# VectorE's root and normalisation moved into the next tile, weights asked for at another point, and a fill moved, in a graph and expert kernel

## What was changed

VectorE's loop body now takes the first low part of a tile, the root of the tile before, the second low part, and the normalisation of the tile before; after the loop the last tile is finished. GpSimd's scaling waits for the normalisation in its new place, and VectorE for GpSimd's multiplication before it writes y_norm again. SyncE asks for w1 after the first-layer products of the expert's last tile, but still behind the load of w2, and for b2, gamma and beta where w1 was asked for. ScalarE does one small Gelu ahead of the loop. At the start GpSimd's fill of `exact` waits for `lohi_ready`, and ScalarE makes four groups of masks, not three, ahead of the turned tiles.

```diff
@@ -278,6 +278,7 @@
                 pool.iota(extra_i[:, 1, :, :], pattern=[[0, EXTRA // NW], [1, NW]], base=0, channel_multiplier=0)
                 pool.iota(limit_i[:, 1:2], pattern=[[0, 1]], base=WN - 1, channel_multiplier=WN).then_inc(consts, 1)
                 pool.memset(hot_lo[:, EC:ECP, :], 0.0).then_inc(consts, 1)
+                pool.wait_ge(lohi_ready, 1)
                 pool.memset(exact[:, :, :], 0.0).then_inc(consts, 1)
 
             @block.vector
@@ -549,11 +550,11 @@
                                    bias=1.0, scale=-1.0).then_inc(lo_ready, 1)
 
                 act.wait_ge(rows_ready, 2)
-                for k in range(3):
+                for k in range(4):
                     low_hots(k)
                 for t in range(TT):
                     take_tile(act, ps_t, st, t, xnT_ready, xnT_turned)
-                for k in range(3, EC // LB):
+                for k in range(4, EC // LB):
                     low_hots(k)
 
                 def take_h(m):
@@ -636,6 +637,8 @@
         def load_w1(sp, e, b):
             sp.dma_start(w1_sb[:, b, :, :], w1[bass.ds(e, 1)].rearrange("e (c p) f -> p (e c) f", p=P)
                          ).then_inc(w1_in[b], 16)
+
+        def load_affine(sp, e, b):
             for i, v in enumerate((b2, gamma, beta)):
                 sp.dma_start(affine[:, b, i, :], v[bass.ds(e, 1)].rearrange("e d -> (e d)").partition_broadcast(P)
                              ).then_inc(affine_in[b], 16)
@@ -702,10 +705,12 @@
                     sp.dma_start(gb[:, :], gate_b.partition_broadcast(P)).then_inc(loaded, 16)
                     sp.dma_start(b1_rows[:, :], b1.rearrange("e (f p) -> (e f) p", p=P)).then_inc(loaded, 16)
                     load_w1(sp, 0, 0)
+                    load_affine(sp, 0, 0)
                     load_w2(sp, 0)
                     sp.wait_ge(xn_ready, TT)
                     sp.dma_start(xn_dram.rearrange("(t p) d -> p t d", p=P), st.xn[:, :, :]).then_inc(xn_stored, 16)
                     load_w1(sp, 1, 1)
+                    load_affine(sp, 1, 1)
                     sp.wait_ge(xn_stored, 16)
                     for b in range(2):
                         sp.wait_ge(w1_in[b], 16)
@@ -903,8 +908,10 @@
                             sp.wait_ge(w2_ready, (e + 2) * W2Q)
                             load_w2(sp, e + 2)
 
+                            sp.wait_ge(h_done, (before + tiles) * 2)
+                            load_w1(sp, e + 2, b)
                             sp.wait_ge(y_ready, before + tiles + 1)
-                            load_w1(sp, e + 2, b)
+                            load_affine(sp, e + 2, b)
 
                     _, n, before = expert(sp, EX // 2 - 1, 1)
                     sp.wait_ge(zeros_ready, 1)
@@ -930,11 +937,11 @@
                         gather()
 
                         pool.wait_ge(affine_in[b], (pair + 1) * 48)
-                        pool.wait_ge(y_normed, g + 1)
+                        pool.wait_ge(y_normed, g + 2)
                         pool.wait_ge(y_stored, (g + 1) * 16)
                         pool.tensor_tensor(y_out[:, :], y_norm[:, :], affine[:, b, 1, :], ALU.mult
                                            ).then_inc(y_scaled, 1)
-                        pool.wait_ge(y_scaled, g + 1)
+                        pool.wait_ge(y_scaled, g + 3)
                         pool.tensor_tensor(y_out[:, :], y_out[:, :], affine[:, b, 2, :], ALU.add
                                            ).then_inc(y_ready, 1)
                         pool.wait_ge(y_ready, g + 2)
@@ -1006,6 +1013,7 @@
                             act.activation(w2_hl[:, b, 0, part, :], w2_sb[:, part, :], ACT.Copy).then_inc(w2_high, 1)
 
                     act.nop().then_inc(h_taken, 2)
+                    act.activation(hT[:, 0, 0:1], st.ones[:, 0:1], ACT.Gelu)
                     take_rows(0)
                     split_w2(1, 0)
                     with act.Fori(0, EX // 2) as pair:
@@ -1048,22 +1056,41 @@
                     split_w2(1, 0)
                     dve.nop().then_inc(y_taken, 1)
                     dve.nop().then_inc(y_done, 1)
+                    dve.nop().then_inc(y_scaled, 2)
+
+                    def take_low(g, i):
+                        dve.wait_ge(h_high, g * 2 + (i + 1))
+                        half = slice(i * 4, i * 4 + 4)
+                        dve.tensor_tensor(hT_hl[:, 1, half, :], hT[:, half, :], hT_hl[:, 0, half, :].bitcast(F32),
+                                          ALU.subtract).then_inc(hT_ready, 1)
+
+                    def root_of_last(step):
+                        rsqrt_steps(dve, step, rs[:, 0:1], mean[:, 1:2], LN_EPS, rs[:, 1:2], rs[:, 2:3])
+
+                    def norm_last(g):
+                        dve.wait_ge(y_scaled, g + 1)
+                        dve.tensor_scalar(y_norm[:, :], y[:, :], mean[:, 0:1], rs[:, 0:1],
+                                          ALU.subtract, ALU.mult).then_inc(y_normed, 1)
+
+                    first_step = kit.dve_chain.on(dve)
+                    dve.memset(mean[:, :], 0.0)
+                    dve.memset(rs[:, :], 0.0)
+                    first_step(dve.memset(y[:, :], 0.0))
                     with dve.Fori(0, EX // 2) as pair:
                         this = None
                         for b in range(2):
                             this = e, tiles, before = expert(dve, pair, b, this)
                             with dve.Fori(0, tiles) as j:
                                 g = (before + j).with_bounds(min_val=0, max_val=MAXT - 1)
-                                for i in range(2):
-                                    dve.wait_ge(h_high, g * 2 + (i + 1))
-                                    half = slice(i * 4, i * 4 + 4)
-                                    dve.tensor_tensor(hT_hl[:, 1, half, :], hT[:, half, :],
-                                                      hT_hl[:, 0, half, :].bitcast(F32), ALU.subtract
-                                                      ).then_inc(hT_ready, 1)
+                                step = LoopChain(dve, own, g * STEPS)
+                                take_low(g, 0)
+                                root_of_last(step)
+                                take_low(g, 1)
+                                norm_last(g)
                                 with dve.If(dve.value_load(first[0:1, bass.ds(g, 1)], min_val=0, max_val=1)):
                                     split_w2(e + 2, 1 - b)
-                                step = LoopChain(dve, own, g * STEPS)
                                 dve.wait_ge(affine_in[b], (pair + 1) * 48)
+                                dve.wait_ge(y_normed, g + 1)
                                 dve.wait_ge(y_done, g + 2)
                                 ins = dve.tensor_tensor(y[:, :], ps_y[:, :], affine[:, b, 0, :], ALU.add)
                                 ins.then_inc(y_taken, 1)
@@ -1071,12 +1098,10 @@
                                 step(dve.bn_stats(stat[:, :], y[:, :]))
                                 dve.memset(rs[:, 0:1], 0.0)
                                 step(dve.bn_aggr(mean[:, :], stat[:, :]))
-                                rsqrt_steps(dve, step, rs[:, 0:1], mean[:, 1:2], LN_EPS, rs[:, 1:2], rs[:, 2:3])
-                                dve.wait_ge(y_ready, g + 1)
-                                dve.tensor_scalar(y_norm[:, :], y[:, :], mean[:, 0:1], rs[:, 0:1],
-                                                  ALU.subtract, ALU.mult).then_inc(y_normed, 1)
-                                dve.wait_ge(y_normed, g + 1)
                                 assert step.n == STEPS
+                    _, n, last = expert(dve, EX // 2 - 1, 1)
+                    root_of_last(LoopChain(dve, own, (last + n) * STEPS))
+                    norm_last(last + n)
 
         with ExitStack() as ctx:
             sem = lambda n: kit.sem(ctx, n)
```

## What the kernel has to compute

```python
scores = xf @ gate_w + gate_b
topk_s, topk_i = jax.lax.top_k(scores, 2)
comb = (one_hot(topk_i, 16) * softmax(topk_s)[..., None]).sum(1)
for eid in range(16):
    h = gelu(xf @ w1[eid] + b1[eid])            # 512 -> 1024
    y = h @ w2[eid] + b2[eid]                   # 1024 -> 512
    mu, var = y.mean(-1), y.var(-1)
    y = (y - mu) / sqrt(var + 1e-5) * gamma[eid] + beta[eid]
    out = out + comb[:, eid] * y
```

## Where the time went without the edit

| | |
|---|---|
| median of 3 runs | 1268.98 us (1264.48 to 1272.15) |
| the profiled execution | 1267.96 us, its span 1266.3 us |
| TensorE busy | 1014.9 us, 80% |
| VectorE, ScalarE, GpSimd busy | 619.8, 480.2, 213.8 us |
| the loop over experts | about 218 to 588 us of the span |
| TensorE busy between 230 and 590 us | 324.23 us, granted clock 0.97 |
| DMA between 230 and 590 us | busy share 0.69, 235 GB/s |
| gather of a tile's rows, median from issue to landing | 6.1 us |
| a load of w1 or w2 (2048 KB), median | 9.4 us |

### One profiled run, no edit

One profiled execution on the slowest core, in us unless ns is written; L12 is line 12 of the kernel. 1 busy time (PEld: TensorE's weight loads), 2 busy tenths in 40 slices (PEclk: granted clock), 3 DMA queues, 4 the chain that ended last, 5 costly groups with the idle time before them and its releaser, 6 DMA issues. The chain is left out here.

```text
span 1266.3 us, 18109 instructions
## 1 busy us (share of the span) xinstructions
PE 1014.9 (80%) x5496; PEld 793.8 (63%) x5497; DVE 619.8 (49%) x1441; ACT 480.2 (38%) x895; POOL 213.8 (17%) x270
## 2 busy tenths in 40 slices
PE   1887973899998989984098969969996998935699
PEld 0334542788887878883087757857785786733464
DVE  8785746645555565652744633333233332226225
ACT  3974511543544545541122233233233332213443
POOL 3000000122332213223300012013202310221000
PEclk9898985989998999998589989989998999977999
DMA  3002045676669596772611244434433432343031
GB/s 112 1 2 116 17 160 175 222 286 197 190 205 332 193 330 232 230 261 84 186 46 72 79 154 101 109 117 115 92 107 107 120 78 81 69 130 137 23 120 58
DMA packets 73702, 172.59 MB, mean 136 GB/s; under 512 B 6816, under 2 KB 7216, under 8 KB 73136
## 3 DMA queue, kind: packets, MB, share of 16 engines
q1 hardware_dynamic: 59744, 134.13, 31.2%
q0 software_dynamic: 10304, 31.22, 9.6%
q10 hardware_dynamic: 3600, 6.56, 1.4%
HBM read 139.61 MB, written 32.28 MB: 136 GB/s over the span
## 5 line engine op out<-in xcount | busy, mean ns | idle before, releaser
L978 PE MATMUL ps_h<-rowsT,w_sb 128*128 128x128 f32 x1536 | 188.2, 287 | 19.5 <-DMA w_sb<-in_L_ffn_w 18.5
L978 PEld LDWEIGHTS ps_h<-rowsT,w_sb 128*128 128x128 f32 x1536 | 186.8, 203 | 24.0 <-issue 22.5
L102 PE MATMUL ps_y<-w_hl,hT_hl 128*128 128x512 f32 x576 | 141.9, 403 | 11.4 <-DVE hT_hl L1060 11.1
L102 PEld LDWEIGHTS ps_y<-w_hl,hT_hl 128*128 128x128 f32 x576 | 107.6, 190 | 39.4 <-DVE hT_hl L1060 15.4
L102 PE MATMUL ps_f<-w_hl,meanT 128*128 128x512 f32 x384 | 95.7, 400 | 2.5 <-DVEq L1659 2.5
L102 PE MATMUL ps_f<-w_hl,xnT 128*128 128x512 f32 x384 | 92.3, 390 | 0.0
L1021 ACT ACTIVATE hT<-ps_h,b1T 128x128 f32<-128x128 f32 x192 | 54.7, 368 | 91.2 <-PE ps_h L978 91.1
L1060 DVE TENSOR_TENSOR hT_hl<-hT,hT_hl 128x512 fp32r<-128x512 f32 x48 | 44.0, 917 | 89.4 <-ACT hT_hl L1026 87.8
L102 PEld LDWEIGHTS ps_f<-w_hl,meanT 128*128 128x128 f32 x384 | 74.0, 194 | 18.3 <-issue 2.7
L1045 DVE TENSOR_TENSOR w_hl<-w_sb,w_hl 128x1024 fp32r<-128x1024 f32 x64 | 74.1, 1221 | 21.6 <-ACT w_hl L1006 21.6
L102 PEld LDWEIGHTS ps_f<-w_hl,xnT 128*128 128x128 f32 x384 | 72.1, 188 | 14.9
(11 more groups left out here) (362 smaller groups left out, 1590.4 us busy)
## 6 DMA issues: line engine op xcount, KB each, us to landing
w_sb<-in_L_ffn_w SPq DMA_DIRECT2D x32, 2048.0 KB, 9.6
h_dram<-h SPq DMA_DIRECT2D x32, 257.0 KB, 3.2
x<-in_L_gnn_Wl SPq DMA_DIRECT2D x8, 1024.0 KB, 5.6
x<-in_L_gnn_Wr SPq DMA_DIRECT2D x8, 1024.0 KB, 5.3
f_sb<-in_L_ffn_f SPq DMA_DIRECT2D x2, 4096.0 KB, 14.4
y_dram<-y_out ACTq DMA_DIRECT2D x25, 256.0 KB, 5.4
count_dram<-count_rows SPq DMA_DIRECT2D x8, 512.0 KB, 2.7
affine<-in_L_ffn_b SPq DMA_DIRECT2D x16, 256.0 KB, 9.4
```

Source lines behind the costliest of these rows:

```text
L102: ins = pe.matmul(ps, left(a, i), right(b, i), start=start and u == 0, stop=stop and u == len(terms) - 1, **kw)
L978: ins = pe.matmul(ps_h[:, f, :], w1_sb[:, b, c, f * P:(f + 1) * P], rowsT[:, c, :], start=c == 0, stop=c == DC - 1)
```

## On the chip

Change in run time: +0.62%.

The changed kernel takes 1279.51 us (median of 16 runs) against 1270.35 us (16 runs) before: ratio 1.0062, 95% interval 1.0037 to 1.0087. The ratio leaves out one slow run of the changed kernel (1790.58 us, at a granted clock of 0.555). It is slower by about 8 us, where 19 to 20 us of gain were forecast. The profiled execution has a span of 1273.2 us against 1266.3 us.

The account below looks back on a forecast made before the run. TensorE was taken to set the pace in the loop over experts, delayed by waits for first-layer weights and low parts. Gains summed as 11.4 + 5 - 8 + 10 - 4 + 5, about 19 us, giving 1249 us, between 1231 and 1263.

Parts of the forecast that it names:

- Weights sooner: Expert loop: w1 requested earlier removes three of six waits, 11.4 us and about 5 us slow products; others grow 8 us.
- Low parts sooner: Expert loop: TensorE's waits for VectorE's low parts of hT fall by about 10 of 11.1 us.
- Gathers later: Expert loop: GpSimd scales a tile some 5 us later, so its next gather loses nearly all slack; 4 us charged.
- Start: Before the loop: cast freed of the fill beside it, graph stage some 6 us sooner; 5 us gain counted.
- strongest way to a slower kernel: Expert loop: gathers 2 us late in all 24 tiles, TensorE clock falls, some 89 us lost, near 1320 us; slower 0.06.

## Looking back

### Why the prediction was wrong

The main cause of the loss is the place of VectorE's root and normalisation, which the change moved into the next tile. Putting them back into their own tile, with everything else of the change kept, took the kernel from 1279.51 to 1244.85 us (spans 1273.2 and 1243.7 us), faster than the kernel before (1270.35 us over sixteen runs, 1267.5 us in the runs beside it). Two other engines' work hung on the normalised tile. GpSimd scales it and only then issues the next gather; ScalarE stores it and only then takes its half of the split of w2, behind which VectorE's half, the bias add and the next tile's low part stand.

- **Weights sooner.** Forecast: three of six waits go, 11.4 us and 5 us of slow products, and 8 us come back in the other three; 8.4 us net. Measured: three waits went, the total fell from 18.5 to 10.8 us, and the first-layer products from 188.2 to 183.2 us, 12.7 us together. The three that stayed follow two experts of one tile each, as forecast. This held, and was somewhat too small.
- **Low parts sooner.** Forecast: the waits fall by about 10 of 11.1 us. Measured: 13.5 us. This step failed. The table load did leave the loop (13 loads of 1.28 us there before, one ahead of it now), and the root no longer stood ahead of the first low part. But I followed only VectorE's and GpSimd's own order, and missed that ScalarE's store waits for the scaled tile and stands ahead of its split. ScalarE sat idle 4.96 us there, and the delay came out at the low part of the next tile. Taking the table loads out was not enough to shorten these waits: with the root and normalisation back in their own tile, the loads still gone and the weights still early, they were 18.1 us. The move itself can do what it was meant for: with the gather put ahead of the scaling and the store behind the split they fell to 3.9 us.
- **Gathers later.** Forecast: nearly all slack lost, 4 us. Measured: 11.7 us in ten waits, and 8.4 us more in second-layer products behind these waits and those for low parts, of which the forecast's sum had none. The mechanism was right; the term was too small. In the tile at 428.22 us of the changed kernel, after waits of 1.25 and 0.86 us, the granted clock was 0.77 and the product took 7.41 us; at 460.38 us, after waits of 0.86 and 2.91 us, it was 0.67 and 8.35 us. At a granted clock of 1.00 (477.2 to 483.1 us) the same product took 5.84 us. The lower figures mean that TensorE ran part of the product at 1.2 GHz instead of 2.4 GHz. The waits alone do not decide it: the products of the last five late tiles took 7.41 to 8.44 us, behind 2.1 to 3.8 us of the two waits together, but those of the first five took 5.88 to 5.89 us behind 2.1 to 2.5 us. What tells the two apart stays open.
- **Start.** Forecast 5 us; 5.2 us stood at 170.69 us of the span, and 3.5 us at the loop. A routing product that had taken 3.61 us took 5.34 us, in a stretch with a granted clock of 0.80 against 0.85. With the root and normalisation back in their own tile the loop began 5.5 us sooner than before (210.36 against 215.86 us), so the term was sized right.

The forecast gave, as its strongest way to a slower kernel, late gathers in all 24 tiles and the clock falling after each, near 1320 us (its terms, 89 us lost against 31 us gained, give about 1327). The direction was that one, but only ten tiles were late, by 1.2 us on average (11.7 / 10), and the clock fell in five of them.

The two new waits are the ends of two paths that meet in the same tile, so removing one does not take its time off the kernel. With only the gather put ahead of the scaling, its waits fell from 11.7 to 0.2 us, those for low parts rose from 13.5 to 26.6 us, and the kernel took 1282.72 us. With only the store put behind the split, the waits for low parts vanished, those for rows rose to 56.1 us, and it took 1304.29 us, because the next w2 load now went out beside the gather. In one tile it went 0.64 us ahead of the gather and not 2.76 us behind it, and the gather landed 8.4 us after its issue instead of 3.8 us. The Trainium skill, DMA: Bandwidth & Descriptors, section "Queues, rings and completion order", says that each DMA engine takes turns between the queues that have work for it, a packet at a time. The trace does not show turns while the gather waited: for 5.5 us after its issue (338.60 to 344.10 us) the gather's queue moved no packet while the loads' queue moved 592, and then its 80 packets came within 2.4 us. In the changed kernel the first came 1.9 us after the issue. What held it back until then is not shown. With both edits the kernel took 1247.42 us with the root and normalisation left where the change put them.

So the order is settled by runs: the deferred normalisation makes y_out late, and y_out held the gather and the split through the order of two other engines' programs. How much of the 22.6 us that the rest of the change gains (1266.3 to 1243.7 us of span) belongs to each of its parts was not run apart. The trace of the kernel with the root and normalisation back in their own tile shows 13.9 us less waiting for w1 (18.5 to 4.6), 9.8 us less in first-layer products (188.2 to 178.4) and a loop that begins 5.5 us sooner, against 7.0 us more waiting for low parts (11.1 to 18.1).

### What to carry to other kernels

When an operation is moved later, follow its result, not its engine: list every engine that waits for it, and what stands behind that wait in each program, down to the first item that the bound engine needs. Here the tile's output was in no hurry itself, but a gather and a weight split stood in line behind it. Where two delays end in the same tile, removing one need not show in the time, and can let a large transfer overtake a small urgent one.

### What the runs showed of the hardware

- A fill by GpSimd (6.91 us) held up a cast by VectorE from int32 to fp16, 8.21 us against 1.35 us without it, but not the statistics of 512 elements a row: eight took 4.83 us beside the fill and 4.82 us without.
- VectorE's split of w2, with two inputs, took 6.82 us for four parts beside GpSimd's scaling (with the store put behind the split) and 4.63 us without, and GpSimd's add 2.15 us against 1.30 us. The Trainium skill, SBUF — State Buffer, section "Who interferes with whom", says that a VectorE instruction with two inputs from SBUF contends with a GpSimd instruction that reads SBUF. The trace agrees.
- With one small Gelu put ahead of ScalarE's loop the table loads left it: 13 loads of 1.28 us before, none in the loop after. The Gelu was not run alone.
- A gather of 256 KB issued 0.64 us behind a weight load took 8.4 us to land, and 3.8 us when issued 2.76 us ahead of one; most of the difference passes before its first packet (5.5 us after the issue against 1.9 us). With both edits, nine gathers between 286 and 520 us with no weight load issued within 8 us of them landed in 3.2 to 3.9 us.
